# Odd end plane as rounded products with a remainder by an accumulating transfer; end terms of layers 3 to 7 by negation and a second transfer; 36 history rows

**Profile.** How to read it: one execution, slowest core, us unless ns; L and a number is a source line. 1 busy time by engine, 2 the same in 40 slices (tenths; PEclk the granted TensorE clock), 3 DMA queues, 4 the chain that set the end, 5 groups by cost and what they waited for, 6 DMA issues and landing times.

```text
span 2070.7 us, 30621 instructions
## 1 busy us (share of the span) xinstructions
PE 1990.4 (96%) x9179; PEld 1537.2 (74%) x9179; DVE 1708.4 (83%) x3131; ACT 946.3 (46%) x2987; POOL 734.8 (35%) x1298
## 2 busy tenths in 40 slices
PE   8998988889999999999999999999999999999986
PEld 7776766667777777777777777777777777777764
DVE  5556777897789898889988888898888887789998
ACT  4445434334544444444444444444444444544442
POOL 2333343333333333333333333333333333443422
PEclk9999999999999999999999999999999999999997
DMA  5321111122122122222221222222122222111111
GB/s 166 105 77 54 47 39 39 47 85 70 54 70 62 54 85 62 62 70 70 66 66 62 62 70 70 69 70 69 56 62 69 70 77 62 54 62 48 61 54 39
DMA packets 49556, 136.33 MB, mean 66 GB/s; under 512 B 6314, under 2 KB 6388, under 8 KB 49396
## 3 DMA queue, kind: packets, MB, share of 16 engines
q1 hardware_dynamic: 49396, 134.38, 21.1%
HBM read 118.37 MB, written 15.99 MB: 65 GB/s over the span
## 4 chain that ended last, share of the span: by engine, by line
PE 84%; DVE 12%; issue 1%; ACT 1%; POOL 0%; DMA 0%; DVEq 0%; SPq 0%; ACTq 0%
PE banks L551 80%; DVE hist_all L1014 6%; PE banks L656 2%; DVE banks L1014 2%; PE banks L601 1%; DVE end_terms L974 1%; DVE banks L947 1%; PE banks L644 1%; DVE mid_terms L967 1%; DVE mid_terms L968 1%; DVE factors L997 0%; PE banks L628 0%; POOL mid_lo L1146 0%; PE banks L530 0%; DMA x_in<-in_x 0%
## 5 line engine op out<-in xcount | busy, mean ns | idle before, releaser
L551 PE MATMUL banks<-end_terms,end_weight 128*128 128x378 f32 (+1 forms) x3072 | 1047.4, 491 | 16.1 <-DVE banks L947 16.1
L1146 POOL TENSOR_TENSOR mid_lo<-mid_terms,mid_hi 128x392 fp32r<-128x392 f32 x512 | 532.0, 1055 | 958.7 <-ACT mid_hi L749 511.7
L551 PEld LDWEIGHTS banks<-end_terms,end_weight 128*128 128x128 f32 x3072 | 579.2, 192 | 362.8 <-issue 27.8
L551 PE MATMUL banks<-mid_hi,w_hi 128*128 128x378 f32 (+1 forms) x1536 | 621.4, 405 | 30.2 <-DVE hist_all L1014 18.6
L551 PE MATMUL banks<-mid_lo,w_hi 128*128 128x378 f32 (+1 forms) x1536 | 521.4, 339 | 0.0
L551 PE MATMUL banks<-mid_hi,w_lo 128*128 128x378 f32 (+1 forms) x1536 | 521.3, 339 | 0.0
L846 ACT ACTIVATE banks<-banks,conv_bias 128x784 f32<-128x784 f32 x217 | 192.5, 887 | 491.8 <-PE banks L551 491.8
L1014 DVE SCALAR_TENSOR_TENSOR hist_all<-hist_all,factors 128x784 f32<-128x784 f32 x349 | 365.5, 1047 | 3.8
L947 DVE TENSOR_TENSOR banks<-first_product,banks 128x392 f32<-128x392 f32 x256 | 145.5, 568 | 256.1 <-PE banks L551 253.0
L1014 DVE SCALAR_TENSOR_TENSOR banks<-hist_all,factors,banks 128x784 f32<-128x784 f32 x330 | 342.2, 1037 | 6.2
L551 PEld LDWEIGHTS banks<-mid_hi,w_hi 128*128 128x128 f32 x1536 | 292.4, 190 | 72.1 <-DVE hist_all L1014 24.8
(11 more groups left out here) (88 smaller groups left out, 1275.6 us busy)
## 6 DMA issues: line engine op xcount, KB each, us to landing
end_weight<-end_weights SPq DMA_DIRECT2D x256, 384.0 KB, 3.0
x_in<-in_x SPq DMA_DIRECT2D x32, 392.0 KB, 3.6
out<-hist_all SPq DMA_DIRECT2D x32, 392.0 KB, 4.1
hist_all<-in_L_conv_conv_w SPq DMA_DIRECT2D x8, 576.0 KB, 4.3
end_weights<-hist_all SPq DMA_DIRECT2D x8, 384.0 KB, 4.5
hist_all<-in_L_conv_ih_w SPq DMA_DIRECT2D x1, 48.0 KB
hist_all<-in_L_conv_hh_w SPq DMA_DIRECT2D x1, 48.0 KB
hist_all<-in_L_conv_conv_b SPq DMA_DIRECT2D x1, 4.0 KB
```

The source lines that it names most:

```text
L551: mm = nc.tensor.matmul(bank[:, o0 * HALF:o1 * HALF], w[:, 3 * (m % 2) + row, :], terms[:, m % 2, (o0 + row - 1) * HALF:(o1 + row - 1) * H ...
L1146: nc.gpsimd.tensor_tensor(mid_lo[t.n % 2][:, m, :], mid_terms[t.n % 2][:, m, :], mid_hi[t.n % 2][:, m, :].bitcast(f32), ALU.subtract).then ...
```

**Starting point.**

| what | before |
|---|---|
| median of 3 runs | 2073.28 us (2071.29 to 2074.23) |
| the profiled execution, its own time | 2072.48 us |
| its span in the trace | 2070.7 us |
| busy: TensorE, VectorE, ScalarE, GpSimd | 1990.4, 1708.4, 946.3, 734.8 us |
| granted TensorE clock, mean | 0.982 |
| chain that ended last | PE 84%, DVE 12%, issue 1%, ACT 1% |
| from 100 to 250 us: PE, DVE | 137.10, 97.19 us of 150 |
| from 250 to 400 us: PE, DVE | 129.35, 115.67 us of 150 |
| from 400 to 800 us: PE, DVE | 392.79, 344.02 us of 400 |
| from 1600 to 1900 us: PE, DVE | 299.03, 243.57 us of 300 |
| from 1900 to 2070 us: PE, DVE | 143.07, 160.44 us of 170 |
| transfers of 392 KB, issue to landing | `x_in` 3.6 us, `out` 4.1 us |
| stream of the end weights, 384 KB | 3.0 us, 256 times |

**Reference program.**

```python
for idx in range(L):                                   # L = 8
    x = relu(conv2d(x, conv_w[idx], 'SAME') + conv_b[idx])
    seq = x.mean((-2, -1))
    ht, ct = dsu(seq, ht, ct)                          # two small linear layers, gates
    if idx != 0:
        hx, cx = ht[-1][0], ct[-1][0]                  # state of image 0
        k = k * dsu(k, hx, cx)
        v = v * dsu(v.mean((-2, -1)), hx, cx)[..., None, None]
        w = softmax(q @ k / sqrt(128))                 # q = seq
        x = x + sum_t w[t] * v[t]                      # over the earlier layers
    k, v = concat(k, q), concat(v, x)
return x
```

**Patch.** Three things change. The odd half's end product (m == 3) runs as three f32r products from `end_hi` and `end_lo`, with rounded weights and their remainders from the stream, and it runs after the even half's end product instead of before it. ScalarE writes `end_hi`, the terms rounded to f32r, and `end_lo`, the negated terms rounded to f32r, and a transfer issued by GpSimd adds the unrounded terms onto `end_lo`; the weights' roundings and remainders are prepared by ScalarE and VectorE for each layer. For layers 3 to 7 of all images but image 0 VectorE's subtraction for the end terms is replaced: ScalarE writes the negated halves into `end_terms`, a GpSimd transfer adds the neighbouring column's values, and ScalarE then writes the edge column over it. `hist_all` has 36 rows, nine of them scratch at first, the ring of streamed weights has 2 buffers of 9 blocks instead of 3 of 6, and the weights are streamed one slot later.

```diff
--- before.py
+++ after.py
@@ -15,17 +15,18 @@
 WIDE_UNTIL = 80
-HIST = 39
-SCRATCH_ROWS = 7
+HIST = 36
+SCRATCH_ROWS = 9
 LOCKSTEP = 28
...
 QUAD = 4
+FIRST_ADDED = 3
 PAIRS = 3
-SLOT_US = 7.5
-W_RING = 3
+SLOT_US = 7.2
+W_RING = 2
 STEP_US = 1.04
@@ -101,6 +102,7 @@
         self.late = self.leads and layer > 0
+        self.direct = self.late or layer < FIRST_ADDED
         self.number = self.attending = self.links = self.head = self.row = None
@@ -147,7 +149,7 @@
     for t in TASKS:
-        busy[t.n - 1] += 0.85
+        busy[t.n - 1] += 0.9 if t.direct else 0.0
         busy[t.n - (1 if t.late else 2)] += 1.0
@@ -220,8 +222,8 @@
-        end_weight = [sb(f"end_weight{b}", [128, 6, 128]) for b in range(W_RING)]
-        end_weights = nc.dram_tensor("end_weights", (L, 128, 6 * 128), f32, kind="Internal").ap()
+        end_weight = [sb(f"end_weight{b}", [128, 9, 128]) for b in range(W_RING)]
+        end_weights = nc.dram_tensor("end_weights", (L, 128, 9 * 128), f32, kind="Internal").ap()
         w_hi = [sb(f"w_hi{l}", [128, 6, 128], f32r) for l in range(L)]
...
@@ -246,7 +250,7 @@
         halves = pieces["halves"].rearrange("p (b m o) -> p b m o", b=2, m=2)
-        staged = pieces["staged"].rearrange("p (b k o) -> p b k o", b=2, k=6)
+        staged = pieces["staged"].rearrange("p (b k o) -> p b k o", b=2, k=12)
         conv_bias_raw = pieces["conv_b"][0:L, :]
...
@@ -500,10 +515,11 @@
                         store(k)
-                if n is not None and n % 3 == 2:
-                    store_weights(n // 3)
-                if AT.get(slot + 2):
-                    stream(AT[slot + 2])
+                m = round_in(slot - 2)
+                if m is not None and m % 3 == 2:
+                    store_weights(m // 3)
+                if AT.get(slot + 1):
+                    stream(AT[slot + 1])
             for k in range(2):
@@ -543,16 +559,22 @@
                     pairs = ((w_hi[l], hi), (w_lo[l], hi), (w_hi[l], lo))
+                elif m == 3:
+                    w, hi, lo = end_weight[t.n % W_RING][:, :, :].bitcast(f32r), end_hi[t.n % 2], end_lo[t.n % 2]
+                    pairs = ((w[:, 3:6], hi), (w[:, 6:9], hi), (w[:, 3:6], lo))
                 else:
                     pairs = ((end_weight[t.n % W_RING], end_terms[t.n % DEPTH]),)
-                for row in rows:
+                parts = [(row, k) for row in rows for k in range(len(pairs))]
+                for row, k in sorted(parts, key=lambda p: p[1]) if m == 3 else parts:
+                    w, terms = pairs[k]
+                    if m == 3 and k == 2 and row == rows[0]:
+                        pe.wait_ge(end_rested, 16 * (t.number + 1))
                     o0, o1 = max(0, 1 - row), H - max(0, row - 1)
-                    for k, (w, terms) in enumerate(pairs):
-                        mm = nc.tensor.matmul(
-                            bank[:, o0 * HALF:o1 * HALF], w[:, 3 * (m % 2) + row, :],
-                            terms[:, m % 2, (o0 + row - 1) * HALF:(o1 + row - 1) * HALF],
-                            start=fresh and row == 1 and k == 0, stop=row == 2 and k == len(pairs) - 1,
-                            skip_group_check=True)
+                    mm = nc.tensor.matmul(
+                        bank[:, o0 * HALF:o1 * HALF], w[:, (3 * m if m < 2 else 0) + row, :],
+                        (terms if m == 3 else terms[:, m % 2])[:, (o0 + row - 1) * HALF:(o1 + row - 1) * HALF],
+                        start=fresh and row == 1 and k == 0, stop=row == 2 and k == len(pairs) - 1,
+                        skip_group_check=True)
                 return mm
@@ -572,15 +594,16 @@
-            def even_end(t):
-                pe.wait_ge(end_formed, t.number + 1)
+            def odd_end(t):
+                some(pe, end_formed, direct_till(t))
                 pe.wait_ge(edges_formed, t.number + 1)
...
                 pe.wait_ge(w_streamed[t.n % W_RING], 16 * sum(u.n % W_RING == t.n % W_RING for u in TASKS[:t.number + 1]))
-                product(t, 3, sum_bank(t))
-
-            def odd_end(t):
-                product(t, 2, diff_bank(t)).then_inc(conv_done, 1)
+                product(t, 2, diff_bank(t))
+
+            def even_end(t):
+                pe.wait_ge(end_rounded, t.number + 1)
+                product(t, 3, sum_bank(t)).then_inc(conv_done, 1)
@@ -680,9 +703,8 @@
                 if prev is not None:
+                    odd_end(prev)
                     even_end(prev)
-                if prev is not None:
-                    odd_end(prev)
                 if late:
@@ -734,13 +756,14 @@
                     act.wait_ge(w_stored[l % 2], 16 * (l // 2))
-                nc.scalar.activation(staged[:, l % 2, r], taps[:, 2, :], ACT.Copy)
-                nc.scalar.activation(staged[:, l % 2, 3 + r], taps[:, 0, :], ACT.Copy)
+                nc.scalar.activation(staged[:, l % 2, 3 + r], taps[:, 2, :], ACT.Copy)
+                nc.scalar.activation(staged[:, l % 2, r], taps[:, 0, :], ACT.Copy)
                 nc.scalar.activation(middle[:, n % 2, :], taps[:, 1, :], ACT.Copy).then_inc(w_gathered, 1)
...
                 act.wait_ge(w_formed, n + 1)
+                nc.scalar.activation(staged[:, l % 2, 6 + r].bitcast(f32r), staged[:, l % 2, r], ACT.Copy)
                 nc.scalar.activation(w_hi[l][:, r:6:3, :], halves[:, n % 2], ACT.Copy).then_inc(w_rounded, 1)
@@ -819,19 +842,47 @@
+            def wait_older(t):
+                if t.layer > 1:
+                    act.wait_ge(attended, t.older.attending + 1)
+                else:
+                    act.wait_ge(relu_done, t.older.number + 1)
+
+            def negate(t):
+
+                some(act, conv_done, done_by(t.n - DEPTH))
+                wait_older(t)
+                nc.scalar.activation(end_terms[t.n % DEPTH][:, :, :], planes(history(t.older)), ACT.Copy,
+                                     scale=-1.0).then_inc(end_negated, 1)
+
             def form_edges(t):
+
                 some(act, conv_done, done_by(t.n - DEPTH))
...
                 if t.layer:
-                    if t.layer > 1:
-                        act.wait_ge(attended, t.older.attending + 1)
-                    else:
-                        act.wait_ge(relu_done, t.older.number + 1)
+                    wait_older(t)
+                    if not t.direct:
+                        act.wait_ge(end_summed, 16 * added_till(t))
                     src = view(history(t.older), HALF - 1, [[PLANE - HALF + 1, 2], [HALF, H]])
...
                 nc.scalar.activation(edge, src, ACT.Copy, scale=-1.0).then_inc(edges_formed, 1)
+
+            def round_end(t):
+
+                some(act, conv_done, done_by(t.n - 2))
+                some(act, end_formed, direct_till(t))
+                act.wait_ge(edges_formed, t.number + 1)
+                terms = end_terms[t.n % DEPTH][:, 1, :]
+                nc.scalar.activation(end_hi[t.n % 2][:, :], terms, ACT.Copy)
+                nc.scalar.activation(end_lo[t.n % 2][:, :], terms, ACT.Copy, scale=-1.0).then_inc(end_rounded, 1)
+
+            def terms_of_ends(cur, near):
+                if near is not None and not near.direct:
+                    negate(near)
+                if cur is not None:
+                    round_end(cur)
@@ -866,12 +917,17 @@
                     joint_relu(quad)
+                alone = not lead and not updates
+                if alone:
+                    terms_of_ends(cur, near)
                 if behind and behind.layer and slot > SCRATCH_FREE:
...
                     own_cells("upd", lead3)
+                if not alone:
+                    terms_of_ends(cur, near)
                 if late:
@@ -902,10 +958,10 @@
                     make_query(prev)
+                if QUADS.get(slot + 1):
+                    joint_copies(QUADS[slot + 1])
                 if near is not None:
                     form_edges(near)
-                if QUADS.get(slot + 1):
-                    joint_copies(QUADS[slot + 1])
                 if updates:
@@ -938,6 +994,8 @@
                 dve.wait_ge(w_rounded, n + 1)
+                nc.vector.tensor_tensor(staged[:, l % 2, 9 + r].bitcast(f32r), staged[:, l % 2, r],
+                                        staged[:, l % 2, 6 + r], ALU.subtract)
                 nc.vector.tensor_tensor(w_lo[l][:, r:6:3, :], halves[:, n % 2], w_hi[l][:, r:6:3, :].bitcast(f32),
@@ -1036,7 +1094,7 @@
                     maximum(behind)
-                if near is not None:
+                if near is not None and near.direct:
                     form_end(near)
@@ -1152,15 +1210,35 @@
+            def add_neighbours(t):
+
+                pool.wait_ge(end_negated, added_till(t))
+                some(pool, end_summed, 16 * added_till(t) - 16)
+                nc.gpsimd.dma_start(
+                    view(end_terms[t.n % DEPTH][:, :, :], 0, [[PLANE + 1, 2], [1, PLANE - 1]]),
+                    view(history(t.older), 1, [[PLANE - 1, 2], [1, PLANE - 1]]),
```

(42 more changed lines are left out.)

**After the run.** The kernel now needs 0.97% less time.

| | before | after |
|---|---|---|
| median of 4 runs | 2073.66 us (2071.29 to 2074.23) | 2052.62 us (2051.29 to 2055.68) |
| after over before, 95% interval | | 0.9903 (0.9886 to 0.992) |
| span of the profiled execution | 2070.7 us | 2049.5 us |
| granted TensorE clock, mean | 0.982 | 0.98 |

A forecast was written before the change was run, and what follows sets the result against it. The prediction took TensorE's own work to bound the middle of the run, full for 72% of the span: 61 us gained there, some 10 at both ends, 6 taken back, giving 2008 us, range 1970 to 2075.

The forecast's parts named there:

- the forecast side: Whole kernel: faster than before, chance 0.76, against 0.05 for within 0.2% and 0.19 for slower.
- TensorE's gain: Odd end plane: three f32 matmuls, 1.92 us, become nine rounded, about 1.59; 0.33 us less per task, 61 us where TensorE is full.
- VectorE's relief: VectorE loses the 0.92 us subtraction in 155 tasks (layers 3 to 7), 143 us, so it stays below TensorE.
- What the new work takes back: Late exponentials, GpSimd's issuing and gaps from fewer history rows take back some of the gain, 6 us.
- The way to the other side: Quad's slot: new ScalarE work and transfer delay VectorE's factors and GpSimd's remainders by more than TensorE gained.
- slower case: Quad's-slot delays cost 0.6 us more per task against 0.33 less, ending near 2140 us; slower had chance 0.19.
- central case: 2008 us expected; ScalarE's new 1.5 us per task mostly fits its 2.27 us wait per relu for TensorE.
- The thin stretches: Both ends of the run, where TensorE is not full: some 10 us more gained.
- the forecast's two gains: TensorE's shorter end products: 61 us where it is full, some 10 more from the thinner stretches at both ends.

**Why the prediction was wrong.**

The kernel was forecast at 2008 us (65 less) in a range of 1970 to 2075, and it took 2052.6 (21 less). The time lies in the range and on the forecast side, and the gain is a third of the forecast. TensorE's work became shorter as forecast; the main cause of the small gain is one slot in four, the quad's slot, in which the gates of the tasks of four slots are worked out together. There the new work on ScalarE and GpSimd makes TensorE wait: with the negation and its transfer kept out of these slots alone the kernel took 2027.6 us, 25.0 less.

**TensorE's gain: right.** The forecast took 0.33 us per task from three f32 matmuls of 0.64 us each turning into nine rounded ones at 0.18. By the 0.18 as written nine are 1.62 us, not the 1.59 that was used, and the gain 0.30; the error is small. Measured, the end products of a task went from 3.84 us (twelve records of 0.32) to 3.50 us, and an ordinary slot of the middle from 7.24 to 6.87 us (medians).

**VectorE's relief: right, and more needed than said.** The forecast had VectorE's lost subtraction only keep it below TensorE. With the split alone, VectorE still subtracting everywhere, the kernel took 2045.7 us; with the subtraction taken from 107 tasks, those not formed in a quad's slot, it took 2027.6. So the relief outside those slots is worth 18 us; TensorE's wait for VectorE's attention terms was 43.0 us in the one and 28.4 in the other. Part of it may be the plan, which also divides these terms otherwise between two slots for 52 tasks; that was not run apart.

**What the new work takes back: the step that failed, by its size.** The forecast put "late exponentials, GpSimd's issuing and gaps from fewer history rows" at 6 us together. The runs put this term at 35: with the negation and its transfer left out of the quads' slots and one history row added, the kernel took 2017.2 us, against 2052.6. That is 29 of the 45 us by which the forecast missed.

- The larger part, and the main cause of the small gain, is the quad's slot, one in four. There the joint gates of a quad, the tasks of four slots, go from TensorE through ScalarE and GpSimd, which writes the factors for the keys, and the next slot's scores on TensorE wait for the last of these factors. The change put ScalarE's negation and rounding ahead of the joint tanh and two issues of over 1 us ahead of GpSimd's products. The last factor came 6.03 us after the gates' matmuls instead of 4.58, and TensorE's wait for it grew from 3.0 to 31.5 us. With the negation and its transfer kept out of these slots alone, the last factor came at 5.37 us, the wait was 5.8 and the time 2027.6 us: 25.0 us back for 25.7 us less waiting. Making this chain longer by 0.7 us (the other transfer issued between the joint cell and the factor) raised the wait to 58.3 us and the time to 2088.6.
- The row is the rest: with 37 history rows instead of 36 the kernel took 2017.2 us against 2027.6 when the quads are freed first. A plan with 36 rows has one more slot in which no task may start; 19.1 us pass there between two tasks' end products, and task 60 comes 7.0 us later. In the changed kernel as it was the row gave 12.2 us (2040.4), but its plan also puts fewer negations into the quads' slots, 34 instead of 48, so part of that is the first loss.

What later exponentials cost was not measured apart.

**The way to the other side was named, and mis-sized.** The prediction had the quad's slot in its slower case, at 0.6 us more per task, ending near 2140 us, which its own range left out. The delay is real, but only the step out of a quad's slot shows it: 7.65 us instead of the some 7.0 that it takes when the factors are in time, so some 0.6 us per quad and not per task. The error of the central case was to count slack per task (2.27 us of waiting ahead of each relu) where the new work met a chain that has its own, smaller slack: before the change, the last factor was ready 1.31 us ahead of the scores (4.58 against 5.89 us after the gates' matmuls, medians). A chain lengthened by 1.45 us, and scores that without the wait would come 0.32 us sooner (at 5.57, as with the quads freed), leave 1.31 - 1.45 - 0.32 = -0.46 us, and the scores did start 0.48 us later than usual behind the matmul before them (0.65 instead of 0.17). The sum is rough: the some 0.15 us from the last factor's end to the scores' start are not in it.

**The thin stretches gave nothing at first.** Some 10 us were counted from both ends of the run. Even with the quads freed and the row added, task 60 starts its end products at 560.6 us, as before (560.5): up to there the shorter end products gained nothing. TensorE's granted clock stood at its lower level (0.5) for 75 us there, against 48 before; whether that took the gain back was not tried. From task 60 to task 235 this kernel is 46 us shorter than the one before, 0.27 us per task instead of the forecast 0.33, and behind task 235 6 us. So the rest of the miss, between 2017 and the 2002 us to which the forecast's two gains (61 and 10 us) alone lead, lies in the start and in some 0.06 us per task of the middle; the cause of the latter stays open.

What also stays open: how the quads' loss divides between ScalarE's 0.84 us and GpSimd's issues. The run that kept the negation out took both away at once, and the two that put work later did not take it out of the chain.

**What to carry to other kernels.**

Work moved to an engine with much idle time is paid where that engine is the only link between two others, not where it idles on average: look also for chains that pass through it only now and then (here in one slot of four), take that chain's slack from the timeline, and subtract both what is put in and what the faster bottleneck engine takes away. If the chain has too little, keep the old form in that slot alone: that was worth more than the whole change (25 us against 21). And a buffer given up for space is priced by running the plan or schedule with it, since here one row too few cost 10 to 12 us.

**What the runs showed of the hardware.**

Issuing a transfer from GpSimd kept it busy for 1.23 us (two planes) and, for one plane, for 0.88 us with no issue just ahead and 1.36 us right behind the other one (medians in the changed kernel); the first joint product right behind such issues took 1.12 us instead of 0.30 (spans on GpSimd are rough). A transfer issued just ahead also came with a later landing. From the page's list of transfers (KB each, median us from issue to landing), first after, then with the split alone:

```profile
end_terms<-hist_all POOLq DMA_DIRECT2D x155, 391.0 KB, 4.5
end_lo<-end_terms POOLq DMA_DIRECT2D x256, 196.0 KB, 4.9
```

```profile
end_lo<-end_terms POOLq DMA_DIRECT2D x256, 196.0 KB, 3.0
```

The same 196 KB land after 3.0 us where no larger transfer is issued in the whole run, and after 4.9 in the median where it was issued in 155 of 256 tasks. The changed kernel alone shows both: 3.07 us in the median for the 103 with nothing issued just ahead, and 5.16 for the 153 right behind the larger one, longer than the larger one's own 4.5. The Trainium skill, "DMA: Bandwidth & Descriptors", section "Anatomy of one DMA — SWDGE (gpsimd) path", fits a transfer of this path by 2.0 us and its bytes over 436e3 per us, which is an estimate of 2.5 us for 196 KB and 2.9 for 391 KB; the traces have 3.0 and 4.5, both of them accumulating ones, and the measurement decides. The same page's "SWDGE vs HWDGE vs iDMA" says that only GpSimd can issue an accumulating transfer; here all were issued there, and no run tried another engine.

TensorE's granted clock fell behind some of its waits and not behind others of like length. Between 600 and 1700 us, with both pieces of the new work moved later in the quad's slot, TensorE waited in 16 quads for 1.57 to 2.15 us, and at the end of 12 of these waits, or within 1.4 us behind it, the clock went from 1.0 to 0.5, from 2.4 to 1.2 GHz. With GpSimd's piece alone moved it waited in 13 quads for 1.52 to 1.65 us, and the clock fell behind one.
